# Four accumulators instead of two for the gelu's input in a language-model trunk, and output products that wait slice by slice

### Which function is being tuned?

```python
x = emb[tokens] + pos_emb[:T][None]
for l in range(L):                                   # L = 4
    x = x + ssm(layernorm(x, ln1_s[l], ln1_b[l]), A_diag[l], B[l], C[l], D[l])
    h = layernorm(x, ln2_s[l], ln2_b[l])
    h = jax.nn.gelu(jnp.einsum('btd,df->btf', h, w1[l]) + b1[l], approximate=False)
    x = x + jnp.einsum('btf,fd->btd', h, w2[l]) + b2[l]
return layernorm(x, lnf_s, lnf_b)
```

### What was edited?

The hidden slices go round four accumulators, the two banks of `pH` and the two banks of `pT[1]`, so slice f waits for the gelu of slice f-4. And the wait of `y_ff` for the low halves moves into the loop over slices: in the first tile, the products of slice f wait for low half f alone.

```diff
@@ -132,6 +132,8 @@
         pH = s.ps("pH", [P, 2, GN])
         pY = s.ps("pY", [P, GT, D])
         pU = pT[0][0:S, 0, :]
+        hidden_in = [pH[:, 0, :], pH[:, 1, :], pT[1][:, 0, :], pT[1][:, 1, :]]
+        HB = len(hidden_in)
@@ -297,7 +299,7 @@
             def gelu(i, k, f):
                 lj = k // NG
                 act.wait_ge(h_done, seen(i, k, FT, f + 1))
-                act.activation(hf[:, f % NH, :], pH[:, f % 2, :], ACT.Gelu, bias=b1[lj][:, f:f + 1],
+                act.activation(hf[:, f % NH, :], hidden_in[f % HB], ACT.Gelu, bias=b1[lj][:, f:f + 1],
                                scale=1.0 / WS).then_inc(gelu_done, 1)
@@ -486,13 +488,14 @@
             def hidden(i, k, f):
                 lj = k // NG
-                if f >= 2:
-                    pe.wait_ge(gelu_done, seen(i, k, FT, f - 1))
+                if f >= HB:
+                    pe.wait_ge(gelu_done, seen(i, k, FT, f - HB + 1))
                 for c in range(KD):
                     x_hi, x_lo = xhi[:, 1, c, :], xlo[:, 1, c, :]
-                    pe.matmul(pH[:, f % 2, :], w1v(whi[lj], c, f), x_hi, start=(c == 0), stop=False)
-                    pe.matmul(pH[:, f % 2, :], w1v(whi[lj], c, f), x_lo, start=False, stop=False)
-                    ins = pe.matmul(pH[:, f % 2, :], w1v(wlo[lj], c, f), x_hi, start=False, stop=(c == KD - 1))
+                    out = hidden_in[f % HB]
+                    pe.matmul(out, w1v(whi[lj], c, f), x_hi, start=(c == 0), stop=False)
+                    pe.matmul(out, w1v(whi[lj], c, f), x_lo, start=False, stop=False)
+                    ins = pe.matmul(out, w1v(wlo[lj], c, f), x_hi, start=False, stop=(c == KD - 1))
                 ins.then_inc(h_done, 1)
@@ -521,13 +524,13 @@
             def y_ff(i, k, t):
                 lj = k // NG
                 tok = slice(t * P, (t + 1) * P)
-                if t == 0:
-                    pe.wait_ge(hlo_done, seen(i, k, FT, FT))
                 if t % 2 == 0:
                     pe.wait_ge(ys_added, seen(i, min(k + 1, K - 1), 2, t // 2 + 1))
                 pe.matmul(pY[:, t, :], sel[:], whi[lj][:, WB2:WE], start=True, stop=False)
                 pe.matmul(pY[:, t, :], sel[:], wlo[lj][:, WB2:WE], start=False, stop=False)
                 for f in range(FT):
+                    if t == 0:
+                        pe.wait_ge(hlo_done, seen(i, k, FT, f + 1))
                     ins = three(pY[:, t, :], hhi[:, f, tok], hlo[:, f, tok], w2v(whi[lj], f), w2v(wlo[lj], f), False, f == FT - 1)
                 if t % 2 == 1:
                     ins.then_inc(yf_done, 1)
```

### What does the profiler show before the change?

The page is one execution under the profiler, slowest core; times in us unless marked ns, Lnnn a source line. Parts: engine busy times, 40 slices in busy tenths (PEclk is TensorE's granted clock), DMA queues, the critical chain, the costliest instruction groups (busy, mean ns, idle before and its releaser), DMA issues. The chain is left out here.

```text
span 2782.3 us, 40782 instructions
## 1 busy us (share of the span) xinstructions
PE 2162.9 (78%) x15418; PEld 1333.2 (48%) x15418; DVE 1575.7 (57%) x2680; ACT 1327.9 (48%) x2252; POOL 333.4 (12%) x368
## 2 busy tenths in 40 slices
PE   2888788893788888882599953665469999999998
PEld 1665556662212322121488842444236656566665
DVE  3556455558878768825377756877453333333332
ACT  1545454442357726771366632544235544444453
POOL 3000000003000500002200024244410000000000
PEclk9999989996679978995799986776569999999999
DMA  4010101300000000001577742000020000000000
GB/s 118 1 37 1 38 1 37 122 1 22 1 1 1 1 1 1 1 1 38 188 237 239 229 133 62 1 1 1 1 62 31 31 2 31 32 31 1 31 1 31
DMA packets 117817, 125.02 MB, mean 45 GB/s; under 512 B 33352, under 2 KB 95246, under 8 KB 117518
## 3 DMA queue, kind: packets, MB, share of 16 engines
q1 hardware_dynamic: 105104, 103.83, 12.2%
q0 software_dynamic: 3840, 10.49, 1.3%
q10 hardware_dynamic: 8704, 8.39, 0.9%
HBM read 99.62 MB, written 23.07 MB: 44 GB/s over the span
## 5 line engine op out<-in xcount | busy, mean ns | idle before, releaser
L1511 ACT ACTIVATE moe_hf<-moe_pH,moe_b 128x512 f32<-128x512 f32 x256 | 174.1, 680 | 360.9 <-PE moe_pH L1642 360.0
L1001 DVE TENSOR_REDUCE attn_qa<-attn_pair 128x1 f16<-128x1024 f32 x256 | 303.8, 1223 | 67.6 <-PE attn_pair L1225 66.8
L904 ACT ACTIVATE attn_arena<-attn_spare 128x512 f32<-128x512 f32 x512 | 269.5, 605 | 95.0 <-PE attn_spare L1252 94.6
L1601 DVE TENSOR_TENSOR moe_hlo<-moe_hf,moe_hhi 128x512 f16<-128x512 f32 x256 | 177.0, 691 | 193.1 <-ACT moe_hhi L1520 191.7
L1658 PE MATMUL moe_pY<-moe_e_hi,moe_hhi 128*128 128x256 f16 x1024 | 279.1, 273 | 0.0
L1661 PE MATMUL moe_pY<-moe_e_hi,moe_hlo 128*128 128x256 f16 x1024 | 279.1, 273 | 0.0
L1660 PE MATMUL moe_pY<-moe_e_lo,moe_hhi 128*128 128x256 f16 x1024 | 279.1, 273 | 0.0
L1640 PE MATMUL moe_pH<-moe_xhi,moe_e_hi 128*128 128x512 f16 x512 | 197.7, 386 | 31.3 <-ACT moe_hf L1511 14.0
L1225 PE MATMUL attn_pair<-attn_kT,attn_qT 64*128 64x512 f16 x512 | 185.8, 455 | 23.6 <-DVE attn_qa L1001 12.8
L1588 DVE SCALAR_TENSOR_TENSOR X<-moe_pY,moe_we,X 128x256 f32<-128x256 f32 x128 | 53.1, 477 | 260.5 <-PE moe_pY L1661 260.5
L1641 PE MATMUL moe_pH<-moe_xlo,moe_e_hi 128*128 128x512 f16 x512 | 197.1, 385 | 0.0
(11 more groups left out here) (395 smaller groups left out, 4915.4 us busy)
## 6 DMA issues: line engine op xcount, KB each, us to landing
moe_up_raw<-in_L_ffn_w_gate_proj SPq DMA_DIRECT2D x32, 512.0 KB, 5.1
moe_up_raw<-in_L_ffn_w_up_proj SPq DMA_DIRECT2D x32, 512.0 KB, 6.5
moe_dn_raw<-in_L_ffn_w_down_proj SPq DMA_DIRECT2D x32, 512.0 KB, 3.8
moe_e_raw<-in_L_ffn_W SPq DMA_DIRECT2D x16, 1024.0 KB
trunk_w_raw<-in_L_tok_w SPq DMA_DIRECT2D x10, 1024.0 KB
rows_x<-trunk_zeros SPq DMA_DIRECT2D x8, 1024.0 KB, 11.1
moe_xr<-rows_x SPq DMA_DIRECT2D x32, 256.0 KB, 6.5
rows_y<-moe_yo ACTq DMA_DIRECT2D x32, 256.0 KB, 6.1
```

What stands on the lines that cost most here:

```text
L904: act.activation(prob[:, n % NP, :], bank[4 + n % NS], ACT.Exp).then_inc(m["exp_done"], 1)
L1001: dve.tensor_reduce(qa[:, t, h, MX, 0:1], slot("max", i, u)[:], AX.XY, ALU.max, negate=True).then_inc(m["mx_done"], 1)
L1511: act.activation(hf[:, f % NH, :], pH[:, f % 2, :], ACT.Relu, scale=1.0 / WS, bias=b1[:, bass.ds(i * 2 + e, 1), f]).then_inc(m["hf_done"], 1)
L1601: dve.tensor_tensor(hlo[:, n, f, :], hf[:, f % NH, :], hhi[:, n, f, :], ALU.subtract).then_inc(m["hlo_done"], 1)
```

### How fast was the old version?

| what | value |
| --- | --- |
| median of 3 runs | 2783.96 us (2782.14 to 2784.81) |
| the profiled execution, its time and span | 2784.11 us, span 2782.3 us |
| busy: PE, PEld, DVE, ACT, POOL | 78%, 48%, 57%, 48%, 12% |
| the trunk's last add | 627.70 to 628.39 us |
| PE busy from 397 to 404, 404 to 414.5, 414.5 to 430 us | 6.84, 7.08, 15.50 us |
| granted clock in those three stretches | 1.00, 0.84, 1.00 |
| trunk gelu (L300) and its high half (L303) | 687 and 629 ns, x128 each |
| trunk low half (L378) | 692 ns, x128 |
| 26 `y_ff` products of 128x256 | 2.84 us, 0.109 us from one to the next |

### Did it help?

The edit saved 0.79% of the run time.

The kernel with the change takes 2762.31 us (2761.57 to 2764.38) against 2784.39 us for the kernel before in the same comparison: a ratio of 0.9921, 95% interval 0.9904 to 0.9939, or 22 us less. The profiled execution took 2764.38 us, its span is 2762.6 us.

A forecast was written before the change was run, and what follows sets the result against it. The trunk was taken as TensorE-bound, except for waits for the gelu (43.6 us) and, in drain turns, low halves (4.3 us). Gains of 11.9 and 4.3 us make 16.2, with 4 for the clock 20 us: 2764 us, range 2752 to 2772.

The forecast's parts named there:

- The new limit: Trunk's 14 overlapped turns: output products start when VectorE's state add ends, about 0.85 us earlier, giving 11.9 us.
- The slice-by-slice wait: First-tile output products: wait per low half is covered by the state add, except in two drain turns, giving 4.3 us.
- The clock: Seven long trunk turns, about 1.75 us each from the half clock: 4 of 12 us taken as won.
- The slower outcome: Trunk: half clock in all 14 turns (12 us lost), added waits in 16 turns (11 us), about 2791 us; slower 0.03.

### Why the forecast of 20 us came close to the 22 us measured, and where its steps were off

The main cause: with four accumulators TensorE finishes the hidden products early, and each of the 14 turns that overlap two groups' work can start its output products when VectorE's add of the state result ends, where before it started them when the hidden and state products ended; that is 0.82 us in a turn at the full clock. And in seven turns the last hidden products no longer fall to the half clock, 1.7 us each. Together with two drain turns that no longer wait for the last low half, this shortened the stretch from the trunk's first hidden product to the last drain turn from 543.44 to 516.87 us; 6 us of these 26.6 came back as lost time by the end of the attention.

**The new limit, right.** The forecast said that the output products would move up only to the end of the state add, which stands behind the last low half of the gelu in VectorE's order, 0.85 us in a turn. Five turns that had the full clock before went from 33.11 to 33.19 us down to 32.29 to 32.37, by 0.81 or 0.82 us each. With three accumulators TensorE still waited 27.8 us for the gelu, and its turns at the full clock were as short as with four (32.37 us). With the add moved ahead of the last two low halves such a turn took 30.82 us and the kernel 2737.46 us. The 43.6 us of waits for the gelu were thus never the size of the gain: 33.1 us of them came back as waits for the low half of the state (14.7 us) and for the add (18.4 us).

**The slice-by-slice wait, right in its place, too large in its size.** The output products were to wait for each low half alone, and this was to act in the two drain turns only (the last turn of each half, which overlaps nothing), for 4.3 us. From the first hidden to the first output product they went from 12.7 to 10.37 us, 2.33 us each. But in the first of them only 0.85 us of this was left at the next hidden product, because the way there from the first output product took 43.06 us instead of 41.58; so the two gave 3.2 us (in the second profiles 4.2), and why that way grew is not shown. With the old wait put back the overlapped turns stayed at 32.3 to 32.7 us. The slower outcome that the forecast named, seven added waits at 0.1 us each, did not show: with the new wait alone, turns at the full clock stayed at 33.1 to 33.2 us.

**The clock, mechanism seen, size wrong.** The forecast took 4 us of the 12 that seven long turns cost, on the idea that the clock would still fall, now partly in the shadow of the add. In the 12 overlapped turns that are not the first of a half it did not fall at all. A long turn of 35.02 us became 32.53 us; 0.82 of that is the moved start, and 1.67 the half clock. Over the seven turns the half clock had cost 11.6 us, and all of it was won in both profiles of the changed kernel. This term of the forecast was thus 7.6 us too small. What the hidden products had before it fell was a pause of 1.15 us and then one of 2.3 us. With three accumulators a pause of 2.3 us in one piece remained, and 6 of 12 turns fell to the half clock again. With four, the pauses are 1.1 to 1.5 us each with 4.1 us of state products between them, and none of 36 turns fell in three profiles (the changed kernel twice, and once with the old wait); with the moved add only the first of the two pauses was left, and none of 12 fell. That the single pause matters, and not the sum, is as far as these runs go: three and four accumulators leave about the same idle time in a turn. Nor does a pause of 2.3 us always bring a fall: with two accumulators and the same pauses in every turn 7 of 12 turns fell, and 6 when only the wait for the low halves was split. What picks the turns stays open.

The Trainium skill, page "TensorE: Matmul & The Clock Gate", section "A second HAM failure mode: psum-queue depth-cycling", says that TensorE's short idles between groups of products that go round PSUM banks can make the clock swing between its two levels. The traces agree for two and three accumulators, where 7 and 6 of 12 turns fell; with four the products go round banks as well and leave about as much idle time as with three, and none fell.

**What was left out: the stretch behind the trunk.** The forecast took everything behind the trunk as unchanged. From the last drain turn's first output product to the attention's last product with v the kernel before took 632.2 us in each of two profiles, and with the change 638.2 and 637.6 us. The extra time lies once in the attention's products with v, from the first to the last (466.7 us instead of 460.5), and once ahead of them (177.2 us instead of 171.7), each time where the granted clock is lower than in the kernel before (0.90 instead of 0.92, and 0.62 instead of 0.65). In eight profiles of six kernels those attention products had two lengths: 460.4 or 460.5 us with 77 us of it at the half clock, five times, and 466.6 or 466.7 us with 97 us at the half clock, three times. The changed kernel showed both, so the longer one is a matter of where the clock falls in that execution and not of the kernel's instructions. It is not a cost of the four accumulators either: with three accumulators and with the moved add, which keeps four, the stretch took 631.9 us. The same effect took the gain of the slice-by-slice wait alone: a trunk shorter by 5.6 us, 637.6 us behind it, and a total of 2784.31 us, ratio 1.0002. What decides where the clock falls stays open; that the attention's pauses meet the clock differently when it starts at another time is only argued, and a plain delay ahead of the attention was not tried.

**The sum.** Forecast: 11.9 for the 14 turns, 4.3 for the drain turns, 4 for the clock, 20 us. Measured in the profiles: 11.8 for the 14 turns (9.8 for the 12 without their clock share, 0.82 and 1.13 for the first turns of the halves), 3.2 for the drain turns (0.85 and 2.33), 11.6 for the clock, 26.6 us in all; less 6.0 behind the trunk and 0.9 ahead of it, 19.7 us between the spans. An underrated term (the clock, 7.6 us more) and one left out (the stretch behind the trunk, 6.0 us back) nearly cancelled, so that the total came this close is luck in part.

### What carries over to other kernels?

A total of waits on one semaphore is not what more buffers give back: here 43.6 us of waits for the gelu turned into 33.1 us of other waits. Write out the next two conditions of the waiting engine with their times: here the state add ended only 0.85 us before the old start, and moving that one add was worth 21 us more in the trunk. A wait split into slices is worth nothing while another wait on the same instruction, through the program order of its engine, already implies all the slices: in the 14 overlapped turns it changed nothing, as the state add ran behind the last slice. And before a gain of a few us is claimed, compare the spans stage by stage: an untouched stage moved by 5 to 6 us with the granted clock and hid a gain of 5.6 us in the trunk.

### What did the runs show of the hardware?

With nearly the same idle time in a turn, one pause of 2.3 us let TensorE fall from 2.4 to 1.2 GHz in 6 of 12 turns, and two pauses of 1.1 to 1.5 us in none of 36. These falls repeat: the kernel before had the same seven long turns in two profiles. The attention's products with v, which no edit touched, took 460.4 to 460.5 us (77 us of it at the half clock, in five profiles) or 466.6 to 466.7 us (97 us at the half clock, in three), and one and the same kernel showed both lengths.
